# The end of an attention and FFN kernel: transposes, copies and passes in another order

**Trace summary.** How to read it: one execution, slowest core, us unless ns; L and a number is a source line. 1 busy time by engine, 2 the same in 40 slices (tenths; PEclk the granted TensorE clock), 3 DMA queues, 4 the chain that set the end, 5 groups by cost and what they waited for, 6 DMA issues and landing times.

```text
span 282.4 us, 5577 instructions; the slowest of 8 cores (279.1 to 282.4 us)
## 1 busy us (share of the span) xinstructions
PE 270.2 (96%) x2090; PEld 239.2 (85%) x2090; DVE 227.1 (80%) x530; ACT 143.6 (51%) x353; POOL 79.5 (28%) x111
## 2 busy tenths in 40 slices
PE   7899999999999999999999999999999999997993
PEld 7689899899899999888999999889999986775661
DVE  0658789669688795698969989898966889999984
ACT  3585668976875751645262443526344343524440
POOL 4430111110110001052616516172353535320112
PEclk9997999999999999999999999999999999999998
DMA  6999402000000000000000000000000000000002
GB/s 118 206 310 304 149 2 74 2 0 2 0 2 0 3 2 0 2 0 2 0 2 1 2 0 2 2 0 1 3 0 2 0 2 0 2 1 0 0 2 74
DMA packets 8250, 9.04 MB, mean 32 GB/s; under 512 B 1888, under 2 KB 6688, under 8 KB 8224
## 3 DMA queue, kind: packets, MB, share of 16 engines
q1 hardware_dynamic: 8224, 8.69, 11.1%
HBM read 8.17 MB, written 0.52 MB: 31 GB/s over the span
## 4 chain that ended last, share of the span: by engine, by line
PE 69%; DVE 18%; issue 5%; ACT 3%; DMA 2%; POOL 1%; SPq 0%; POOLq 0%; DVEq 0%; ACTq 0%
PE bank L1280 14%; PE bank L1346 10%; PE bank L1313 8%; PE bank L1319 5%; PE bank L1325 4%; PE bank L1367 4%; PE bank L1296 4%; PE bank L1379 4%; DVE U L1010 4%; PE bank L1416 4%; PE bank L1404 3%; PE bank L1390 3%; DVE mom L994 2%; DMA W<-L_attn_w_kv 2%; PE bank L1432 2%
## 5 line engine op out<-in xcount | busy, mean ns | idle before, releaser
L414 POOL TENSOR_TENSOR W<-U,w 128x512 f32<-128x512 f32 x32 | 41.3, 1290 | 33.4 <-DVE U L1010 33.4
L1010 DVE SCALAR_TENSOR_TENSOR U<-U,gates,mom 128x256 f32<-128x256 f32 x64 | 32.8, 552 | 0.0
L1280 PE MATMUL bank<-wkv_high,cur_high 128*128 128x512 f32 x64 | 28.2, 440 | 1.3 <-DVE wkv_low L789 0.7
L994 DVE SCALAR_TENSOR_TENSOR mom<-mom,gates,bank 128x256 f32<-128x256 f32 x64 | 27.6, 472 | 0.4 <-PE bank L1416 0.4
L388 POOL CAST cur_high<-yT 128x256 fp32r<-128x256 f32 x10 | 4.6, 461 | 80.3 <-PE bank L1280 55.6
L1280 PE MATMUL bank<-wkv_low,cur_high 128*128 128x512 f32 x64 | 25.3, 395 | 0.0
L1280 PE MATMUL bank<-wkv_high,cur_low 128*128 128x512 f32 x64 | 25.2, 394 | 0.0
L1432 PE MATMUL bank<-wgu,raw_gate 128*128 128x320 f32 (+1 forms) x64 | 20.7, 464 | 0.6 <-ACT raw_gate L569 0.6
L396 POOL TENSOR_TENSOR vrs<-vss,neghalf 128x4 f32<-128x4 f32 x8 | 8.7, 1088 | 40.9 <-DVE vss L885 40.9
L554 ACT ACTIVATE W<-kk,token_weight 128x128 f32<-128x128 f32 x64 | 20.1, 389 | 0.0
L1035 DVE SCALAR_TENSOR_TENSOR dh<-dsl,bank 128x512 f32<-128x512 f32 x12 | 8.2, 687 | 12.2 <-PE bank L1325 12.2
(11 more groups left out here) (188 smaller groups left out, 684.7 us busy)
## 6 DMA issues: line engine op xcount, KB each, us to landing
W<-L_attn_w_kv SPq DMA_DIRECT2D x2, 512.0 KB, 8.1
mom<-L_attn_w_combine SPq DMA_DIRECT2D x1, 1024.0 KB, 13.3
wq<-L_attn_w_q SPq DMA_DIRECT2D x1, 1024.0 KB, 14.5
raw_down<-L_ffn_w_down SPq DMA_DIRECT2D x1, 704.0 KB, 10.3
raw_gate<-L_ffn_w_gate SPq DMA_DIRECT2D x1, 640.0 KB, 8.6
raw_up<-L_ffn_w_up SPq DMA_DIRECT2D x1, 640.0 KB, 8.5
W<-L_attn_w_kv SPq DMA_DIRECT2D x2, 256.0 KB, 6.2
wgu<-window SPq DMA_DIRECT2D x1, 512.0 KB, 6.1
```

The costliest lines, as they stand in the source:

```text
L414: nc.gpsimd.tensor_tensor(W_v[:, h:h + 2, c, :], u, w01[:, None, :].broadcast_to([P, 2, 2 * DH]), ALU.add).then_inc(pool_W, 1)
L994: nc.vector.scalar_tensor_tensor(out=mom_v[:, h, :], in0=mom_v[:, h, :], scalar=gates_v[:, h, chunk:chunk + 1], in1=dW_bank[pair][c][:, e ...
L1010: nc.vector.scalar_tensor_tensor(out=u_new, in0=u_old, scalar=gates_v[:, H + h, chunk:chunk + 1], in1=mom_v[:, h, :], op0=ALU.mult, op1=AL ...
L1280: ins = mm(dst[:, :], cur_v[load % 2][x][:, k, :], w[y][:, k, c0:c0 + GW], start=(k == 0 and j == 0), stop=(stop and k == KD - 1 and j == ...
```

**Old kernel.**

| what | number |
|---|---|
| time, median of 3 runs | 284.36 us (283.97 to 284.38) |
| time of the profiled execution | 284.32 us |
| its span, slowest core (8 cores: 279.1 to 282.4) | 282.4 us |
| busy share: TensorE, VectorE, ScalarE, GpSimd | 96%, 80%, 51%, 28% |
| 251.0 to 256.3 us: TensorE, VectorE, ScalarE busy | 4.15, 5.09, 2.46 of 5.30 us |
| 256.3 to 260.3 us | 3.42, 4.00, 1.29 of 4.00 us |
| 260.3 to 265.2 us | 4.85, 4.53, 1.97 of 4.90 us |
| 265.2 to 269.2 us | 3.75, 3.90, 1.39 of 4.00 us |
| 269.2 to 273.4 us | 3.86, 3.81, 1.76 of 4.20 us |
| 273.4 to 282.4 us | 3.93, 4.96, 1.03 of 9.00 us |

**Computes.**

```python
def fp4_quant_dequant(x):                  # blocks of 16 along the last dim
    scale = jnp.maximum(jnp.max(jnp.abs(xb), axis=-1, keepdims=True) / 6.0, 1e-12)
    xn = xb / scale
    idx = jnp.searchsorted(_MID, jnp.abs(xn))
    return (_GRID[idx] * jnp.sign(xn) * scale).reshape(shape)

def fp4_linear(x, w):
    return jnp.einsum('bsk,nk->bsn', fp4_quant_dequant(x), fp4_quant_dequant(w))

x = _layernorm(x + attention(x))           # x: 4 x 1024 x 256, f32
gate = fp4_linear(x, w_gate)               # 704 columns
y = fp4_linear(x, w_up)
h = jax.nn.silu(gate) * y
x = _layernorm(x + fp4_linear(h, w_down))
```

**Modification.** On TensorE the transposes of tile 0 move ahead of the first halves of tile 2, and those of tile 1 between the two halves of tile 3. ScalarE's copies of these transposes move in its program to match: tile 0's ahead of `square_hidden(1, 1)`, tile 1's ahead of `square_hidden(2, 1)`. On VectorE the last two passes of tile 3's tokens (L948, L953) come ahead of the same passes of tile 1's hidden halves. No instruction is added or dropped.

```diff
@@ ScalarE
             retrieve_vT(RLAST)
+            for s in range(2):
+                h_transposed(0, s)
             square_hidden(1, 1)
             silu_gate(2, 1)
             square_hidden(1, 0)
             silu_gate(2, 0)
             ups_out(2, 0)
-            h_transposed(0, 0)
             square_tokens(OWN - 1)
-            h_transposed(0, 1)
             turn(("end", OWN - 1))
+            for s in range(2):
+                h_transposed(1, s)
             square_hidden(2, 1)
             silu_gate(3, 0)
             square_hidden(2, 0)
             ups_out(3, 0)
             silu_gate(3, 1)
             ups_out(3, 1)
-            for s in range(2):
-                h_transposed(1, s)
             square_hidden(3, 0)
@@ VectorE
             go(h10, 1)
             go(tokens, 5)
             by_turns(h11, h10, tokens, steps=1)
-            by_turns(h11, tokens, h10, tokens, steps=1)
-            by_turns(h11, h10, steps=1)
+            go(tokens)
+            by_turns(h11, h10, steps=2)
             go(h21, 1)
@@ TensorE
             combine(RLAST)
+            for s in range(2):
+                down_transposes(0, s)
             hidden_half(2, 0, 0)
             hidden_half(2, 0, 1)
-            for s in range(2):
-                down_transposes(0, s)
             for s in range(2):
                 down(0, s)
             pe.wait_ge(dve_res, RLAST + 1)
             turn(("end", OWN - 1))
             pe.wait_ge(turn_act, len(TURNS) + 2)
+            for part in range(2):
+                hidden_half(3, 0, part)
             for s in range(2):
-                for part in range(2):
-                    hidden_half(3, s, part)
+                down_transposes(1, s)
+            for part in range(2):
+                hidden_half(3, 1, part)

             for j in range(1, OWN):
-                for s in range(2):
-                    down_transposes(j, s)
+                if j > 1:
+                    for s in range(2):
+                        down_transposes(j, s)
                 for s in range(2):
                     down(j, s)
```

**Forecast.** The prediction took VectorE, without slack from 256 us, to bound the kernel. The square's 0.8 us delay, with VectorE's 0.25 inside it, was to reach the end nearly whole: 285.15 us, 0.28% slower, between 284.3 and 285.6.

**After the run.** Run time went up by 0.69%.

The changed kernel takes 286.31 us (median of 5 runs, 285.49 to 287.77) against 284.36 us; the ratio is 1.0069 with a 95% interval of 1.0038 to 1.0100. It is slower, as forecast, but by 1.95 us and not 0.8, and the time lies above the range. The profiled execution took 285.49 us. Medians and ratios are those of the fast runs: of the batch with the experiments, six of the 25 runs of the kernel before (304.52 to 325.46 us) and one of the ten with the first tile's part alone (289.51 us) are left out as slow.

The account below looks back on a forecast made before the run.

Parts of the forecast that it names:

- the first tile's early turn: TensorE and ScalarE, tail: fills idle time, first down projection starts about 1.2 us sooner, but off the path.
- VectorE's chain sets the end: From 256 us VectorE has no slack and TensorE waits for it; a shift of its chain reaches the end nearly whole.
- the token tile's two last passes, put ahead of the hidden ones: VectorE, last token tile: two broken overlaps cost about 0.25 us more before the third tile's hidden chain.
- The gain on the other side: TensorE, fourth tile: its matmuls start at 259.75 in place of 260.35, as the token tile's last pass comes earlier.
- the square, held behind the second tile's copies: ScalarE, third tile: the square starts at about 263.8 instead of 263.01, 0.8 us later with the 0.25 inside it.
- TensorE reaches the second down projection sooner and then waits: TensorE, tail: reaches the second down projection about 0.85 us sooner, but then waits for VectorE's chain.
- VectorE might regain the delay: VectorE, between third and fourth tiles: TensorE's 0.85 us come through, 283.5 us; faster by over 0.2% was given 0.09.

**Why the prediction had the direction right and the size wrong.**

The main cause of the measured 1.95 us is TensorE's clock. The change opens idle stretches on TensorE, around the turn (the transposes of the last token tile) and ahead of the third tile's down projection. Behind them the granted clock fell from 1.00 to 0.50 on five of eight cores in the profiled execution. The tail, from the last token tile's first rounding pass to the last result's add, became 1.69 us longer by it on four of them and 1.43 on the fifth. With the idle stretches filled by transposes that nothing reads, and all else of the change kept, the clock stayed at 1.00 in the tail on every core and the kernel took 284.88 us against 284.20 for the kernel before in the same batch. About 0.6 us of the loss is thus the new order (0.57 in the tail of a core that kept its clock, 0.68 between the medians), and about 1.3 us (1.95 - 0.68) the clock.

The step that failed is that idle time on TensorE was taken as free: the first tile's early turn was called off the path, and the wait that TensorE gains was put at nothing. The time is that of the slowest core, so a fall on one late core is enough. The clock also falls near 20 us on some cores of every kernel here, the kernel before among them; in the profiled execution core 1, one of the two slowest, fell at both places. So a single execution does not show the price, and the medians do.

- **That VectorE's chain sets the end, and a shift of it arrives nearly whole: right.** On the cores with full clock ScalarE's square of the third tile, which VectorE waits for, came 0.65 us later and the last result 0.57 us later. On the core that fell at the third tile's down projection it was TensorE that made the end late.
- **That the token tile's two last passes, put ahead of the hidden ones, cost VectorE about 0.25 us: right.** With the second tile's transposes and copies put back where they were and the stretch around the turn filled, the square came 0.26 us late and the last result 0.19 us late. The gain on the other side came as well: the fourth tile's gate and up matmuls start 0.69 us earlier, where 0.6 was estimated.
- **That the square, held behind the second tile's copies, comes 0.8 us later: the mechanism was right, the size a little high.** It came 0.65 us later. In the changed kernel the first of ScalarE's copies started 0.53 us behind the transposes, where 0.58 was taken, and the matmuls ahead of them had started 0.09 us earlier than estimated. By this term alone the time would be 284.36 + 0.57 = 284.9 us; in the batch with the experiments it was 284.88 with the clock held.
- **That the first tile's early turn is off the path, since the next work waits for VectorE: this step failed.** Its work is off the path, but its place was not free: in the kernel before, the first tile's down projection kept TensorE busy until the turn, with no wait between. With that part of the change alone the kernel took 285.61 us, 1.41 us more than before. Four cores kept the clock and had a tail 0.05 us shorter than before; on four the clock fell after 1.35 us of waiting ahead of the turn and 0.58 behind it, and the tail was 1.4 to 1.7 us longer. That this wait caused those falls was not tested by filling it in that kernel.
- **That TensorE reaches the second down projection sooner and then waits: right as an order of events, but the wait was priced at nothing.** TensorE reached it 1.10 us sooner, where 0.85 was estimated, and then idled for 1.85 us ahead of the third tile's down projection, where there had been 0.34. With only the stretch around the turn filled, two of eight cores still fell there, 1.25 us each, and the kernel took 286.54 us.
- **That VectorE might regain the delay and the kernel come out faster, named as the strongest way to the other side: hardly.** 0.65 us at the square became 0.57 at the end, so 0.08 was regained.

The Trainium skill's "TensorE: Matmul & The Clock Gate", section "What's actually happening", says that a gate sets TensorE's clock by how busy the engine has been recently, with half and full rate as the two states. The rows of the tail agree: 0.50 and 1.00, a fall behind idling on some cores and none where the idling was filled.

A fall at the fourth tile's first eight matmuls, behind the turn, was a rival that the prediction lacked. An estimate from rows of before: eight matmuls that last 2.6 us at a granted clock of 1.00 last twice that, 5.2, at 0.50, and all of the difference lies ahead of the square. The clock came back before the eight had ended, and they took 1.69 us more.

What stays open is why the clock falls on some cores and not on others. In the changed kernel TensorE was busy 1.15 of 2.46 us ahead of the fourth tile's halves on core 4, which kept the clock, and 1.16 of 2.47 us on core 1, which lost it. Why the kernel with only the stretch around the turn filled is no faster than the one with none filled, although fewer of its cores fell in the profile, isn't settled either. It has 4 runs; in each of them the slowest core had a mean granted clock of 0.988, which in the profiled one is a core that fell both near 20 us and in the tail.

**What to carry to other kernels.**

Work that is off the path may still be what keeps TensorE's clock up: before moving it, look at what TensorE does in the place that it leaves, and read the granted clock of each core there afterwards. Where a chain on another engine set the end, TensorE arriving earlier gained nothing here and opened a wait; if the order must stay, transposes that nothing reads can fill it, as here for 1.43 us (286.31 to 284.88, in two batches whose medians of the kernel before differ by 0.16). And on an engine that runs in order, a copy put ahead of the one operation that another engine waits for delays that engine's whole chain, here by 0.38 us.

**What the runs showed of the hardware.**

- Falls came behind idle stretches of 0.6 to 1.9 us. Behind 0.73 and 0.58 us of idling with 0.41 us of transposes between, four of eight cores fell to 0.50; behind 1.85 us in one piece, one of the four that had not fallen already, and two of eight with the stretch around the turn filled by transposes that nothing reads. Before, idling of 1.19 us ahead of the first down projection, with matmuls behind it, and 0.58 us behind the turn showed no fall on any core.
- Falls are not tied to the idle stretches of the tail alone. In the kernel before, core 0 ran at a granted clock of 0.50 from 21 to 24 us, with TensorE busy 1.81 of the 2.00 us from 18 to 20; the other seven cores did not fall there.
- Nearly the same activity gives a fall on one core and none on the next, so one core's trace does not show the risk: all eight have to be read. The busy times by stretch of core 7 and of core 4 after, around the third tile's down projection:

```profile
265.67:268.40 2.73, 0.88 (x8) 0.64 (x7) 2.47 (x8) 1.05 (x3) 0.57 (x2) 1.00 0.00 0
268.40:273.03 4.63, 4.63 (x12) 3.26 (x12) 3.97 (x14) 0.74 (x3) 0.81 (x1) 0.63 0.00 0
```

```profile
265.60:268.30 2.70, 0.85 (x8) 0.61 (x7) 2.44 (x8) 1.06 (x3) 0.57 (x2) 1.00 0.00 0
268.30:271.20 2.90, 2.90 (x12) 2.06 (x12) 2.70 (x9) 0.73 (x3) 0.00 (x0) 1.00 0.00 0
```

TensorE was busy nearly the same share ahead, 0.88 of 2.73 us and 0.85 of 2.70, and then came a granted clock of 0.63 on one core and 1.00 on the other.
